# A fused attention and FFN layer: the last half batch split into single tiles, and work of the first batch moved between ScalarE and VectorE

## The chip, the cores and the metric

One core of one Trainium2 chip. The metric is the device time of one execution of the whole kernel in microseconds, the median of several runs. Each engine has its own program and runs it strictly in order; the programs meet only at semaphores.

## The reference

The input x is 4 batches of 512 tokens with 256 features in bf16. With 16 heads of 16 features and 704 hidden features the reference computes

```python
x = x + attn(layernorm(x))         # qkv = x @ W_qkv + b_qkv, scores / 4, causal mask, softmax, @ V, @ W_out + b_out
x = x + ffn(layernorm(x))          # down(silu(gate(x)) * up(x)), each a product with (wq - 128) * scale
```

The weights wq_gate, wq_up and wq_down come as int32 values of 0 to 31. The output is float32.

## The kernel before, in words

**Units.** A unit m is one tile of 128 queries with four heads of one batch: 4 batches x 4 tiles x 4 groups of heads = 64 units. The causal mask makes a tile qt need 128 x (qt + 1) keys, so units have 128, 256, 384 or 512 columns for each head. A batch is done in two halves of eight units: first tiles 0 and 3 in turn, then tiles 1 and 2 in turn. Halves are numbered c = 0 to 7; half c holds the units 8c to 8c + 7.

**Slots.** Every engine's program is one loop over slots n = 0 to 89. In slot n PE computes the scores of unit n, ScalarE copies them out of PSUM to `probs`; VectorE takes the maximum of unit n - 2 in four steps (`maximum`) and subtracts it (`subtract_max`), ScalarE takes the exponential of unit n - 3, VectorE sums unit n - 5 (`sum_exponentials`) and divides it (`divide_by_sum`), the SP queue issues the DMA that transposes it, and PE multiplies unit n - 8 with V (`head_products`). For tile 0 the subtraction is ScalarE's (L390).

**After attention.** What follows a half is put into slots 8c + HALF_SLOT (L77): ScalarE copies the products of the half out (`heads_out`, 8c + 16), PE transposes them (OT, + 17), multiplies with W_out (W, + 18), VectorE adds bias and residual and starts the second norm in two slots (`add_bias_out`, `add_residual`, `second_norm`, "res", + 19 and + 20), ScalarE centres and scales, PE transposes the result (FT, + 21). The FFN has six hidden tiles, one a slot: `gate_up` on PE from + 22 (12 matmuls of 256 queries), `gate_tanh` on ScalarE one slot later, `gate` and `hidden` on VectorE two slots later, `down` on PE from + 25, and `finish` on VectorE at + 32. OT, W, FT and the projections of the next batch share one PSUM bank and are done in one fixed order (`MIX`).

**Order inside a slot** decides who waits behind whom. On PE: scores, mixed steps (OT, W, FT), gate_up, down, and last head_products of unit n - 8. On VectorE: first fold of the maximum, `add_bias_out`, `gate`, sum, second fold, `add_residual`, `hidden`, third fold, norm statistics, half of the division, maximum, `finish`, the rest of the division, subtraction. On ScalarE: scores out, `heads_out`, norm scale, mixed steps, tanh, exponential.

**One accumulator for the FFN's output.** All halves accumulate `down` in the same PSUM tile `ps_y`, so the first down matmul of half c waits until `finish(c - 1)` has read it:

```python
                if t == 0:
                    pe.wait_ge(wd_ready, 2)
                    if c > 0:
                        pe.wait_ge(y_done, c)
```

**First batch.** Beside it the int32 weights are prepared. ScalarE writes wq - 128 as float32 (two passes, slot 0) and three bf16 parts of each matrix (slots 1, 4, 7; L413); between them VectorE subtracts each part from what is left (`rests`, slots 3 and 6; L631). ScalarE subtracts 128 from the down weights (slot 6), VectorE scales them (slot 9). For batches 1 to 3 ScalarE centres and scales the first norm.

Of the kernel before, what the change touches and what calls it, by code (L numbers as in the profile page):

```python
# [5 lines left out]
def preln_attention_ffn(nc, x, w_qkv, b_qk, b_v, w_out, b_out, wq_gate, wq_up, wq_down, s_gate, s_gate_rest,  # L6
# [11 lines left out]
    B, S, D = x.shape  # L18
# [11 lines left out]
    C = 2 * B  # L30
# [10 lines left out]
    TILES = ((0, 3), (1, 2))  # L41
# [6 lines left out]
    PAIR_COLS = GH * P * 6  # L48
# [5 lines left out]
    LAST = N + LAG_PV + 18  # L54

    def unit(m):

        b, r = divmod(m, U)
        i, j = divmod(r, UH)
        return b, i, j // 2, TILES[i][j % 2]  # L60

    def width(m):
        return P * (unit(m)[3] + 1)


    small0 = [sum(unit(k)[3] == 0 for k in range(m)) for m in range(N + 1)]

    bank0 = [0]
    for m in range(N):
# [10 lines left out]
    KEYS_SLOT = {0: QKV_SLOT["K0"] + 2, 1: QKV_SLOT["K1"] + 3}  # L80
    MIX = [(-1, name, 0) for name in QKV]
    MIX += sorted([(U * b + QKV_SLOT[name], name, b + 1) for b in range(B - 1) for name in QKV] +
                  [(UH * c + HALF_SLOT[name], name, c) for c in range(C) for name in ("OT", "W", "FT")])
# [5 lines left out]
    def half_at(n, name, steps=1):  # L89

        for c in range(C):
            k = n - UH * c - HALF_SLOT[name]
            if 0 <= k < steps:
                return c, k
        return None

    with ExitStack() as ctx:
# [42 lines left out]
        probs = sb("probs", [P, PAIRS, PAIR_COLS], bf16)  # L140
# [63 lines left out]
        w_whole = sem("w_whole")  # L204
        w_rest = sem("w_rest")
        wd_whole = sem("wd_whole")
# [9 lines left out]
        def unit_cols(m):  # L216

            first = 0 if m % 2 == 0 else GH * 2 * P
            return probs[:, m // 2 % PAIRS, first:first + GH * width(m)]
# [11 lines left out]
        def gate_up_bank(c, t):  # L231
            return ps_f[:, (HT * c + t) % 2, :].rearrange("p (j s) -> p j s", j=2)
# [10 lines left out]
        def _(sp):  # L243
# [14 lines left out]
            def store(c):  # L258
                b, i = divmod(c, 2)
                sp.wait_ge(y_done, c + 1)  # L260
                lo, hi = TILES[i]
                sp.dma_start(out[b].rearrange("(t p) d -> p t d", p=P)[:, lo:hi + 1:hi - lo, :],
                             y_out[:, c % 2, :, :]).then_inc(stored[c % 2], 16)
# [14 lines left out]
            for n in range(LAST):  # L278
                b, r = divmod(n, U)
                if b < B - 1:  # L280
                    for t in range(2):
                        k = r - KEYS_SLOT[t]
                        if 0 <= k < 4:
                            if t == 0 and k == 0:
                                sp.wait_ge(zeroed, 2)
                            load_keys(b + 1, t, 2 * k, 2)
                if 0 <= n - LAG_SUM < N:
                    transpose_probs(n - LAG_SUM)
                if half_at(n, "y"):
                    store(half_at(n, "y")[0])  # L290
            for a in range(2):
                sp.wait_ge(stored[a], 16 * C // 2)

        @block.gpsimd
        def _(pool):
# [15 lines left out]
            for n in range(LAST):  # L311
# [3 lines left out]
                if half_at(n, "res", 2) and half_at(n, "res", 2)[1] == 1:  # L315
                    c = half_at(n, "res", 2)[0]
                    deviation(n2, c, HQ, B * QT + HQ * c)

        @block.scalar
        def _(act):  # L320
            def mix_out(name, at):
# [8 lines left out]
                elif name == "OT":  # L330
                    done = nc.scalar.copy(oT[:, at % 2, :, :].rearrange("p k s -> p (k s)"), ps_t[:, 0:KT * HALF])
                elif name == "W":
                    done = nc.scalar.copy(p_sb[:, at % 2, :, :], ps_x[:, :].rearrange("p (t d) -> p t d", t=HQ))
                elif name == "FT":
                    done = nc.scalar.copy(x1T[:, at % 2, :, :].rearrange("p k s -> p (k s)"), ps_t[:, 0:KT * HALF])
# [5 lines left out]
            def heads_out(c):  # L341
                act.wait_ge(unit_done, UH * (c + 1))
                nc.scalar.copy(o_all[:, c % 2, :, :], ps_o[:, :, :]).then_inc(o_out, 1)  # L343

            def scores_to_sbuf(m):
                qt = unit(m)[3]
                w = HEADS_PER_BANK[qt] * width(m)
                if m >= 2 * PAIRS:
                    act.wait_ge(in_probsT[(m - 2 * PAIRS) % XQ], 16 * ((m - 2 * PAIRS) // XQ + 1))
# [5 lines left out]
            def exponentials(m):  # L355
                if unit(m)[3] == 0:
# [6 lines left out]
            def norm_centre(sems, k, tiles, t0, b0, which):  # L363
# [5 lines left out]
            def norm_scale(sems, k, tiles, t0, b0, which):  # L369
                act.wait_ge(sems["centred"], tiles * (k + 1))  # L370
# [7 lines left out]
            def first_norm(b, step):  # L378
                step(n1, b, QT, QT * b, lambda t: QT * b + t, 0)

            def second_norm(c, step):
                b, i = divmod(c, 2)
                step(n2, c, HQ, B * QT + HQ * c, lambda t: QT * b + TILES[i][t], 1)

# [8 lines left out]
            def gate_tanh(c, t):  # L393
                k = HT * c + t
                act.wait_ge(gu_ready, k + 1)
                if k >= 2:
                    act.wait_ge(gated_done, k - 1)
                nc.scalar.activation(tanh_g[0:HP[t], k % 2, :], gate_up_bank(c, t)[0:HP[t], 0, :], ACT.Tanh,  # L398
                                     scale=half_gate[0:HP[t], t:t + 1]).then_inc(tanh_done, 1)

            def whole_weights(n):
                for j, (src, whole, dst) in enumerate(((wg_i, wg_f, wg), (wu_i, wu_f, wu))):
                    if n == 0:
                        if j == 0:
                            act.wait_ge(in_ffn, 16 * 4)
                        nc.scalar.activation(whole, src[:, :, :], ACT.Copy, bias=-ZERO_POINT).then_inc(w_whole, 1)
                    for part, slot in enumerate((1, 4, 7)):
                        if n == slot:
                            if part == 0:
                                act.wait_ge(w_whole, j + 1)  # L410
                            else:
                                act.wait_ge(w_rest, 2 * (part - 1) + j + 1)
                            nc.scalar.copy(dst[:, part, :, :], whole).then_inc(w_whole, 1)  # L413
                if n == 6:
                    nc.scalar.activation(wd[:, 0:HT - 1, :], wd_i[:, 0:HT - 1, :], ACT.Copy,
                                         bias=-ZERO_POINT).then_inc(wd_whole, 1)
                    nc.scalar.activation(wd[0:HP[-1], HT - 1, :], wd_i[0:HP[-1], HT - 1, :], ACT.Copy,
                                         bias=-ZERO_POINT).then_inc(wd_whole, 1)
# [10 lines left out]
            for n in range(LAST):  # L429
# [3 lines left out]
                if half_at(n, "heads_out"):  # L433
                    heads_out(half_at(n, "heads_out")[0])
                if b < B - 1 and r == NORM1_SLOT + 2:
                    first_norm(b + 1, norm_scale)
                if half_at(n, "FT") and half_at(n, "FT")[0] < C - 1:
                    second_norm(half_at(n, "FT")[0], norm_scale)
                for name, at in mix_at(n):
                    mix_out(name, at)  # L440
                if half_at(n - 1, "gate", HT):
                    gate_tanh(*half_at(n - 1, "gate", HT))
                if 0 <= n - LAG_EXP < N:
                    exponentials(n - LAG_EXP)
                if b < B - 1 and r == NORM1_SLOT + 1:
                    first_norm(b + 1, norm_centre)
                if half_at(n + 1, "FT") and half_at(n + 1, "FT")[0] < C - 1:
                    second_norm(half_at(n + 1, "FT")[0], norm_centre)
                whole_weights(n)

        @block.vector
        def _(dve):
            def norm_stats(sems, k, tiles, t0, b0):
# [3 lines left out]
            def norm_variance(sems, k, tiles, t0):  # L457
                dve.wait_ge(sems["stat"], tiles * (k + 1))
# [3 lines left out]
            def norm_round(sems, k, tiles, t0):  # L462
                dve.wait_ge(sems["var"], tiles * (k + 1))
# [10 lines left out]
            def norm_centre(sems, k, tiles, t0, b0, which):  # L474
# [8 lines left out]
            def norm_scale(sems, k, tiles, t0, b0, which):  # L483
                dve.wait_ge(sems["centred"], tiles * (k + 1))
# [7 lines left out]
            def first_norm(b, phase):  # L492
                t0, at = QT * b, lambda t: QT * b + t
                if phase == 0:
                    norm_stats(n1, b, QT, t0, at)
                elif phase == 1:
                    norm_variance(n1, b, QT, t0)
                elif phase == 2:
                    norm_round(n1, b, QT, t0)
                elif phase == 3:  # L500
                    norm_eps(n1, b, QT, t0)
                    if b == 0:
                        norm_centre(n1, b, QT, t0, at, 0)
                elif phase == 4:
                    norm_invert(n1, b, QT, t0)
                elif b == 0:
                    norm_scale(n1, b, QT, t0, at, 0)

            def second_norm(c, phase):
                b, i = divmod(c, 2)  # L510
                t0, at = B * QT + HQ * c, lambda t: QT * b + TILES[i][t]
                if phase == 0:
                    dve.wait_ge(x1_ready, c + 1)
                    norm_stats(n2, c, HQ, t0, at)
                elif phase == 1:
                    norm_variance(n2, c, HQ, t0)
                elif phase == 2:
                    norm_round(n2, c, HQ, t0)
                elif phase == 3:
                    norm_eps(n2, c, HQ, t0)  # L520
                    if c == C - 1:
                        norm_centre(n2, c, HQ, t0, at, 1)
                elif phase == 4:
                    norm_invert(n2, c, HQ, t0)
                elif c == C - 1:
                    norm_scale(n2, c, HQ, t0, at, 1)

            def add_bias_out(c):
                dve.wait_ge(x_read, USE["W", c] + 1)
                p = p_sb[:, c % 2, :, :]  # L530
                nc.vector.tensor_tensor(p, p, bias_out[:, :].unsqueeze(1).to_broadcast([P, HQ, D]), ALU.add).then_inc(p_biased, 1)

            def add_residual(c):
                b, i = divmod(c, 2)
                dve.wait_ge(p_biased, c + 1)
                lo, hi = QT * b + TILES[i][0], QT * b + TILES[i][1]
                v = x_sb[:, lo:hi + 1:hi - lo, :]
# [359 lines left out]
```

## Time and profile before

| | |
|---|---|
| median of 3 runs | 365.55 us (364.26 to 367.39) |
| the profiled execution, as timed | 365.08 us |
| its span in the trace | 363.3 us |
| busy in the span: PE, VectorE, ScalarE, GpSimd | 241.2, 320.7, 265.8, 15.2 us |
| mean granted clock of TensorE | 0.845 of full speed |

The span runs from the first to the last instruction; 1.78 us of the timed execution lie around it. PE is TensorE, PEld its weight loads, DVE is VectorE, ACT is ScalarE, POOL is GpSimd. The granted clock is 1.00 at 2.4 GHz and 0.5 at 1.2 GHz.

### The profile page before, as it was taken

The numbers are of one execution on the slowest core, as the hardware profiler recorded it, in microseconds if no ns is written. First come the engines' busy times: TensorE is split into PE (matmuls) and PEld (weight loads), VectorE is DVE, ScalarE is ACT, GpSimd is POOL, SyncE is SP. The second block draws the span as 40 slices with busy tenths as digits, with TensorE's granted clock in tenths as the row PEclk, the third lists the DMA queues.
The fourth block names the chain that finished last, engine by engine and source line by source line (L and its number), as shares of the span: only waits on it lengthen the run. The fifth ranks groups of instructions, "written<-read, shape, count | busy, mean of one in ns | idle before, by whom it ended". The sixth has DMA issues, their size and how long they took to land.

```text
span 363.3 us, 6562 instructions
## 1 busy us (share of the span) xinstructions
PE 241.2 (66%) x2050; PEld 169.8 (47%) x2064; DVE 320.7 (88%) x1523; ACT 265.8 (73%) x475; POOL 15.2 (4%) x22
## 2 busy tenths in 40 slices
PE   0645454646249675948768785678587855679996
PEld 0312122424116564736546674456355644557874
DVE  5656999999998999998997999999989999993642
ACT  1499999985998987749989887857979678253220
POOL 6010000000100000001000000000000000000000
PEclk9975656675666998789969896999799989899999
DMA  6700044463444443424234443443545335443000
GB/s 185 266 20 1 18 81 80 81 117 71 91 74 83 80 80 63 91 48 104 55 62 79 110 80 70 94 102 61 73 73 103 72 60 101 94 82 76 0 31 29
DMA packets 93155, 28.55 MB, mean 79 GB/s; under 512 B 85888, under 2 KB 92608, under 8 KB 93120
## 3 DMA queue, kind: packets, MB, share of 16 engines
q1 hardware_dynamic: 92096, 27.87, 37.3%
q10 hardware_dynamic: 1024, 0.27, 0.4%
q8 instruction: 16, 0.26, 0.3%
q14 instruction: 19, 0.16, 0.1%
HBM read 4.00 MB, written 2.10 MB: 17 GB/s over the span
## 4 chain that ended last, share of the span: by engine, by line
DVE 54%; ACT 22%; PE 16%; issue 4%; DMA 1%; POOL 0%; SPq 0%; ACTq 0%; DVEq 0%
DVE folded_sum L596 12%; DVE probs L609 9%; DVE probs L587 8%; ACT probs L353 7%; PE ps_f L815 6%; PE ps_y L828 5%; DVE fold_b L573 3%; DVE hid L623 3%; DVE top L581 3%; ACT xn L374 3%; DVE gated L617 3%; ACT probs L361 3%; ACT centred L366 2%; DVE fold_c L576 2%; DVE stats L455 2%
## 5 line engine op out<-in xcount | busy, mean ns | idle before, releaser
L783 PE MATMUL ps_s<-k_alone,q_dense 128*128 128x128 bf16 (+3 forms) x254 | 69.9, 353 | 64.4 <-ACT probs L353 63.0
L353 ACT CAST probs<-ps_s 128x512 bf16<-128x512 f32 (+1 forms) x176 | 85.4, 559 | 33.9 <-PE ps_s L786 27.2
L361 ACT ACTIVATE probs<-probs 128x512 bf16<-128x512 bf16 (+1 forms) x64 | 82.0, 1281 | 6.2 <-DVE probs L587 5.7
L596 DVE SCALAR_TENSOR_TENSOR folded_sum<-probs 128x64 bf16<-128x64 bf16 (+3 forms) x256 | 67.3, 316 | 2.4 <-ACT probs L361 2.4
L783 PEld LDWEIGHTS ps_s<-k_alone,q_dense 128*128 128x128 bf16 x256 | 26.7, 110 | 91.2 <-ACT probs L353 80.0
L609 DVE TENSOR_SCALAR probs<-probs,rtotal 128x128 bf16<-128x128 bf16 (+3 forms) x256 | 64.2, 292 | 0.0
L815 PE MATMUL ps_f<-x1T,wg 128*128 128x256 bf16 (+1 forms) x288 | 42.9, 289 | 28.3 <-DVE hid L623 28.2
L828 PE MATMUL ps_y<-wd_i,hid 128*128 128x256 f32 (+1 forms) x192 | 56.6, 424 | 0.0
L587 DVE TENSOR_SCALAR probs<-probs,top 128x512 bf16<-128x512 bf16 (+2 forms) x192 | 47.9, 310 | 0.0
L815 PEld LDWEIGHTS ps_f<-x1T,wg 128*128 128x128 bf16 (+1 forms) x288 | 27.5, 105 | 40.5 <-DVE hid L623 34.4
L786 PE MATMUL ps_s<-mask,ident 128*128 128x128 bf16 x192 | 45.4, 246 | 0.3 <-issue 0.2
L815 PE MATMUL ps_f<-x1T,wu 128*128 128x256 bf16 (+1 forms) x288 | 42.0, 285 | 0.0
L828 PEld LDWEIGHTS ps_y<-wd_i,hid 128*128 128x128 f32 (+1 forms) x192 | 36.1, 207 | 7.3 <-issue 3.4
L398 ACT ACTIVATE tanh_g<-ps_f,half_gate 128x256 f32<-128x256 f32 (+1 forms) x48 | 24.0, 500 | 16.6 <-PE ps_f L815 16.6
L617 DVE SCALAR_TENSOR_TENSOR gated<-tanh_g,ps_f 128x256 f32<-128x256 f32 (+1 forms) x48 | 19.8, 412 | 16.9 <-ACT tanh_g L398 16.9
L800 PEld LDWEIGHTS ps_o<-v_all,probsT 128*128 128x128 bf16 x640 | 26.8, 102 | 12.4 <-issue 4.8
L815 PEld LDWEIGHTS ps_f<-x1T,wu 128*128 128x128 bf16 (+1 forms) x288 | 30.0, 104 | 4.0
L800 PE MATMUL ps_o<-v_all,probsT 128*128 128x16 bf16 x640 | 26.8, 173 | 2.1 <-ACT o_all L343 2.1
L298 POOL TENSOR_TENSOR dev<-veps,half 128x2 bf16<-128x2 bf16 (+1 forms) x12 | 9.9, 829 | 326.6 <-DVE minus_mean L471 326.6
L623 DVE SCALAR_TENSOR_TENSOR hid<-gated,both,ps_f 128x256 f32<-128x256 f32 (+1 forms) x48 | 22.6, 472 | 0.4
L786 PEld LDWEIGHTS ps_s<-mask,ident 128*128 128x128 bf16 x192 | 20.6, 107 | 0.8 <-issue 0.8
L390 ACT ACTIVATE probs<-probs,minus_top 128x128 bf16<-128x128 bf16 x64 | 20.9, 427 | 0.0
(89 smaller groups left out, 316.7 us busy)
## 6 DMA issues: line engine op xcount, KB each, us to landing
out<-y_out SPq DMA_DIRECT2D x8, 256.0 KB, 2.8
k_alone<-k_dense SPq DMA_DIRECT2D x64, 16.0 KB, 1.8
probsT<-probs SPq DMA_TRANSPOSE x64, 3.7
x_sb<-in_x SPq DMA_DIRECT2D x1, 768.0 KB, 8.9
wg_i<-in_wq_gate SPq DMA_DIRECT2D x1, 704.0 KB, 8.7
wu_i<-in_wq_up SPq DMA_DIRECT2D x1, 704.0 KB, 8.3
wd_i<-in_wq_down SPq DMA_DIRECT2D x1, 640.0 KB, 8.3
wqkv<-in_w_qkv SPq DMA_DIRECT2D x1, 384.0 KB, 6.4
```

The lines of the kernel that those rows point to most:

```text
L353: nc.scalar.copy(unit_cols(m)[:, w * i:w * (i + 1)], ps_s[:, k % RING, 0:w]).then_inc(scores_out, 1)
L361: nc.scalar.activation(unit_cols(m), unit_cols(m), ACT.Exp, scale=SCALE).then_inc(exp_done, 1)
L587: done = nc.vector.tensor_scalar(v, v, top[:, m % U, h:h + 1], None, ALU.subtract)
L596: done = nc.vector.scalar_tensor_tensor(folded_sum[:, h, 0:w], v[:, 0:w], 1.0, v[:, w:2 * w], ALU.mult, ALU.add, accum_out=total[:, m % U, ...
L609: done = nc.vector.tensor_scalar(v, v, rtotal[:, m % U, h:h + 1], None, ALU.mult)
L617: nc.vector.scalar_tensor_tensor(gated[0:HP[t], k % 2, :], tanh_g[0:HP[t], k % 2, :], 1.0, gate_up_bank(c, t)[0:HP[t], 0, :], ALU.add, ALU ...
L623: nc.vector.scalar_tensor_tensor(hid[0:HP[t], c % 2, t, :], gated[0:HP[t], k % 2, :], both[0:HP[t], t:t + 1], gate_up_bank(c, t)[0:HP[t], ...
L783: done = nc.tensor.matmul(bank[:, w * j:w * (j + 1)], q_dense[:, b % 2, h // 8, P * qt:P * qt + P], k_alone[:, b % 2, h, 0:w], start=(qt > ...
L786: done = nc.tensor.matmul(bank[:, w * (j + 1) - P:w * (j + 1)], ident[:, :], mask[:, 0, :], start=False, stop=True)
L800: done = nc.tensor.matmul(ps_o[:, TILES[i].index(qt), f:f + HD], probsT[:, m % XQ, (qt + 1) * h + kb, :], v_all[:, QT * b + kb, f:f + HD], ...
L815: done = nc.tensor.matmul(gate_up_bank(c, t)[0:h, j, :], w[:, p // KT, p % KT, P * t:P * t + h], x1T[:, c % 2, p % KT, :], start=(p == 0), ...
L828: done = nc.tensor.matmul(ps_y[:, q, :], hid[0:h, c % 2, t, P * q:P * q + P], wd[0:h, t, :], start=(t == 0 and q == 0), stop=(t == HT - 1) ...
```

## The change

1. The last half batch (tiles 1 and 2 of batch 3) becomes two parts: part 7 is tile 2 with all four groups of heads (units 56 to 59), part 8 is tile 1 (units 60 to 63). There are nine parts, C = 9. Each of the two has its own projection, norm and FFN of 128 queries, and does two hidden tiles in one job, three jobs in all. Their FFN output accumulates in banks of `ps_s` that the scores have left; parts 0 to 6 still use `ps_y`.
2. What follows parts 5 to 8 gets a table of slots, `LAST_SLOT`. For part 5 the FFN starts at slot 60 instead of 62 and down at 63 instead of 65; for part 6 at 67 instead of 70 and 69 instead of 73, with tanh, gate and hidden in the slot of gate_up itself. `finish` of part 4 stays in slot 64, that of part 5 goes from 72 to 69, that of part 6 from 80 to 75. The loop has 82 slots instead of 90. VectorE centres and scales the second norm of part 6 too (before: of the last half alone).
3. The ring of `probs` places the last eight units by their widths.
4. Beside the first batch: the first part of the bf16 weights is written from the int32 values at once, and the third by VectorE's subtraction itself, so ScalarE has four weight passes instead of eight; the down weights are shifted and scaled in one VectorE instruction each, so ScalarE's two are gone; VectorE centres and scales the first norm of batch 1, and subtracts the maximum of batch 0's tile 0 units. VectorE waits for all weights before its loop.

```diff
+    PART = [(b, tiles) for b in range(B) for tiles in ((0, 3), (1, 2))][:-1] + [(B - 1, (2,)), (B - 1, (1,))]
+    C = len(PART)
+    NQ = [len(tiles) for _, tiles in PART]
+    FIRST = [G * sum(NQ[:c]) for c in range(C + 1)]
+    JOBS = [[(t,) for t in range(HT)] if nq == HQ else [(t, t + 1) for t in range(0, HT, 2)] for nq in NQ]
...
-    LAST = N + LAG_PV + 18
+    LAST = N + LAG_PV + 10
...
+    def sub_on_act(m):
+        return unit(m)[3] == 0 and m >= U
...
+    LAST_SLOT = {C - 4: {"heads_out": 56, "OT": 56, "W": 57, "res": 58, "FT": 60, "gate": 60, "down": 63, "y": 69},
+                 C - 3: {"heads_out": 64, "OT": 64, "W": 65, "res": 65, "FT": 67, "gate": 67, "down": 69, "y": 75},
+                 C - 2: {"heads_out": 68, "OT": 68, "W": 69, "res": 69, "FT": 72, "gate": 73, "down": 75, "y": 78},
+                 C - 1: {"heads_out": 73, "OT": 73, "W": 74, "res": 74, "FT": 76, "gate": 76, "down": 78, "y": 81}}
+
+    def slot_of(c, name):
+        return LAST_SLOT[c][name] if c in LAST_SLOT else FIRST[c] + HALF_SLOT[name]
+
+    def jobs_at(n, name, late=0):
+
+        at = [(c, n - slot_of(c, name) - (late if c < C - 3 else 0)) for c in range(C)]
+        return [(c, k) for c, k in at if 0 <= k < len(JOBS[c])]
...
+        def y_bank(c):
+
+            return ps_y[:, :, :] if c < C - 2 else ps_s[:, c - (C - 2), 0:D].rearrange("p (q d) -> p q d", q=1)
...
-            def whole_weights(n):
+            def weight_parts(n):
...
                     if n == 0:
...
+                        nc.scalar.activation(dst[:, 0, :, :], src[:, :, :], ACT.Copy, bias=-ZERO_POINT).then_inc(w_parts, 1)
+                    if n == 4:
+                        act.wait_ge(w_rest, j + 1)
+                        nc.scalar.copy(dst[:, 1, :, :], rest).then_inc(w_parts, 1)
...
+            def gate(c, job):
+
+                dve.wait_ge(tanh_done, HT * c + JOBS[c][job][-1] + 1)
...
+                    if part == 0:
+                        nc.vector.scalar_tensor_tensor(rest, src[:, :, :], -ZERO_POINT, w[:, 0, :, :], ALU.add,
+                                                       ALU.subtract).then_inc(w_rest, 1)
+                    else:
+                        nc.vector.tensor_tensor(w[:, 2, :, :], rest, w[:, 1, :, :], ALU.subtract).then_inc(w_rest, 1)
...
+            dve.wait_ge(in_ffn, 16 * 4)
...
+            def down(c, job):
+
+                for t in JOBS[c][job]:
+                    pe.wait_ge(hid_ready, HT * c + t + 1)
+                    if t == 0:
+                        pe.wait_ge(wd_ready, 2)
+                        if c < C - 2 and c > 0:
+                            pe.wait_ge(y_done, c)
+                        if c >= C - 2:
+                            pe.wait_ge(scores_out, bank0[N])
```

## Rows read from the trace of the kernel before

**Rows 1.** The page's 40 slices: busy tenths, and the granted clock of TensorE.

```profile
PE   0645454646249675948768785678587855679996
DVE  5656999999998999998997999999989999993642
PEclk9975656675666998789969896999799989899999
```

**Rows 2.** Windows: start:end, length, busy us of each engine, clock, DMA share, GB/s.

```profile
18.00:60.00 42.00, 19.09 (x87) 8.27 (x87) 33.68 (x129) 41.08 (x66) 1.01 (x1) 0.64 0.21 39
60.00:84.00 24.00, 14.79 (x152) 9.32 (x151) 24.00 (x126) 19.89 (x37) 0.00 (x0) 0.64 0.45 88
```

**Rows 3.** VectorE's four longest waits from 18 to 60 us: total, times, longest.

```profile
DVE folded_sum L596 <- ACT probs L361: 2.4, 1, 2.4
DVE fold_a L567 <- ACT probs L353: 2.0, 2, 1.3
DVE wg_i L631 <- ACT wg L413: 1.7, 1, 1.7
DVE rdev L481 <- POOL dev L298: 1.1, 1, 1.1
```

**Rows 4.** Groups by shape: busy us, mean ns of one, idle before them.

```profile
L476 DVE TENSOR_SCALAR centred<-x_sb,mean_r 128x256 bf16<-128x256 bf16 x6 | 1.3, 279 | 0.0
L488 DVE TENSOR_SCALAR xn<-centred,rdev 128x256 bf16<-128x256 bf16 x6 | 2.0, 391 | 0.2
L609 DVE TENSOR_SCALAR probs<-probs,rtotal 128x128 bf16<-128x128 bf16 x64 | 12.9, 243 | 0.0
L596 DVE SCALAR_TENSOR_TENSOR folded_sum<-probs 128x192 bf16<-128x192 bf16 x64 | 18.9, 349 | 0.0
L596 DVE SCALAR_TENSOR_TENSOR folded_sum<-probs 128x128 bf16<-128x128 bf16 x64 | 14.7, 282 | 0.0
L617 DVE SCALAR_TENSOR_TENSOR gated<-tanh_g,ps_f 128x256 f32<-128x256 f32 x40 | 16.5, 414 | 15.6 <-ACT tanh_g L398 15.6
L623 DVE SCALAR_TENSOR_TENSOR hid<-gated,both,ps_f 128x256 f32<-128x256 f32 x40 | 18.9, 472 | 0.3
```

**Rows 5.** Timeline around slots 63 to 67: start, length, instruction, idle before.

```profile
304.70 0.55 PE L800 MATMUL ps_o<-v_all,probsT 128*128 128x16 bf16 x16
...
309.28 1.30 PE L815 MATMUL ps_f<-x1T,wg 128*128 128x256 bf16 x6 [4.03 <-DVE hid L623]
...
310.19 0.68 DVE L646 TENSOR_TENSOR y_out<-ps_y,x_sb 128x512 f32<-128x512 f32 x1
...
315.73 1.03 PE L828 MATMUL ps_y<-wd_i,hid 128*128 128x256 f32 x4
...
317.54 0.59 ACT L333 CAST p_sb<-ps_x 128x512 bf16<-128x512 f32 x1 [3.09 <-PE ps_x L751]
...
319.53 0.41 DVE L531 TENSOR_TENSOR p_sb<-p_sb,bias_out 128x512 bf16<-128x512 bf16 x1
```

**Rows 6.** Timeline at half speed: the four down matmuls of one hidden tile.

```profile
185.85 2.02 PE L828 MATMUL ps_y<-wd_i,hid 128*128 128x256 f32 x4
```

**Rows 7.** Timeline of the tail.

```profile
328.72 0.81 PE L815 MATMUL ps_f<-x1T,wg 128*128 128x256 bf16 x6
...
342.87 0.48 DVE L488 TENSOR_SCALAR xn<-centred,rdev 128x256 bf16<-128x256 bf16 x2
...
344.64 0.82 PE L815 MATMUL ps_f<-x1T,wg 128*128 128x256 bf16 x6
...
356.00 3.92 PE L828 MATMUL ps_y<-wd_i,hid 128*128 128x256 f32 x16
359.96 0.69 DVE L646 TENSOR_TENSOR y_out<-ps_y,x_sb 128x512 f32<-128x512 f32 x1 [2.42 <-PE ps_y L828]
```

**Rows 8.** Windows of the tail, as in group 2.

```profile
328.00:345.00 17.00, 16.47 (x147) 13.38 (x146) 8.65 (x28) 5.16 (x11) 0.73 (x1) 1.00 0.17 40
345.00:360.00 15.00, 14.69 (x99) 11.40 (x96) 6.03 (x14) 2.83 (x6) 0.00 (x0) 1.00 0.05 19
```

More of the change, by code:

```diff
@@ L216, in unit_cols @@
         def unit_cols(m):
[L218 to L219 removed]
+            first = RING_AT[m] * GH * P
+            return probs[:, first:first + GH * width(m)]
         def unit_heads(m):
@@ new lines, in hidden @@
+            def hidden(c, job):
+                for t in JOBS[c][job]:
+                    k = HT * c + t
+                    dve.wait_ge(gated_done, k + 1)
+                    nc.vector.scalar_tensor_tensor(hid[0:HP[t], c % 2, t, 0:P * NQ[c]], gated[0:HP[t], k % 2, 0:P * NQ[c]],
+                                                   both[0:HP[t], t:t + 1], gate_up_bank(c, job, t, 1), ALU.mult,
+                                                   ALU.mult).then_inc(hid_ready, 1)
+            def rests(part):
+                for j, (src, rest, w) in enumerate(((wg_i, wg_f, wg), (wu_i, wu_f, wu))):
+                    dve.wait_ge(w_parts, 2 * part + j + 1)
+                    if part == 0:
+                        nc.vector.scalar_tensor_tensor(rest, src[:, :, :], -ZERO_POINT, w[:, 0, :, :], ALU.add,
+                                                       ALU.subtract).then_inc(w_rest, 1)
+                    else:
+                        nc.vector.tensor_tensor(w[:, 2, :, :], rest, w[:, 1, :, :], ALU.subtract).then_inc(w_rest, 1)
@@ L676, in _ @@
                     first_norm(b + 1, 2 * norm1)
+                if n == NORM1_SLOT + 2:
+                    first_norm(1, 5)
                 if res:
                     add_bias_out(res[0]) if res[1] == 0 else second_norm(res[0], 2)
-                if gu:
-                    gate(*gu)
+                for job in gates:
+                    gate(*job)
                 if has_old:
@@ L688, in _ @@
                     add_residual(res[0]) if res[1] == 0 else second_norm(res[0], 3)
-                if gu:
-                    hidden(*gu)
+                for job in gates:
+                    hidden(*job)
                 if n in (3, 6):
@@ L715, in _ @@
                     divide_by_sum(old, (2, 3))
-                if has_new and unit(new)[3] > 0:
+                if has_new and not sub_on_act(new):
                     subtract_max(new)
@@ L819, in down @@
[L819 to L831 removed]
+                    pe.wait_ge(hid_ready, HID0[k - 1])
@@ new lines, in gate_up @@
+                for t in JOBS[c][job]:
+                    h = HP[t]
+                    for j, w in enumerate((wg, wu)):
+                        for p in range(PARTS * KT):
+                            done = nc.tensor.matmul(gate_up_bank(c, job, t, j), w[:, p // KT, p % KT, P * t:P * t + h],
+                                                    x1T[:, c % 2, p % KT, 0:cols], start=(p == 0),
+                                                    stop=(p == PARTS * KT - 1))
+                done.then_inc(gu_ready, 1)
@@ new lines, in down @@
+            def down(c, job):
+                for t in JOBS[c][job]:
+                    pe.wait_ge(hid_ready, HT * c + t + 1)
[5 more added lines that the diff above has]
+                            pe.wait_ge(scores_out, bank0[N])
+                    h = HP[t]
+                    for q in range(NQ[c]):
+                        done = nc.tensor.matmul(y_bank(c)[:, q, :], hid[0:h, c % 2, t, P * q:P * q + P], wd[0:h, t, :],
+                                                start=(t == 0 and q == 0), stop=(t == HT - 1), skip_group_check=True)
+                    if t == HT - 1:
+                        done.then_inc(y_ready, 1)
@@ L845, in _ @@
                     mix_in(name, at)
-                if half_at(n, "gate", HT):
-                    gate_up(*half_at(n, "gate", HT))
-                if half_at(n, "down", HT):
-                    down(*half_at(n, "down", HT))
+                for job in jobs_at(n, "gate"):
+                    gate_up(*job)
+                for job in jobs_at(n, "down"):
+                    down(*job)
                 if 0 <= n - LAG_PV < N:
```

307 lines of the change are left out of this document (141 added, 166 removed).

## The prediction

> **What bounds the kernel now.** I read the slices first [rows 1]. VectorE is at 9 tenths from slice 5 to slice 35, so up to about 327 us the kernel goes at VectorE's pace; in the last four slices VectorE falls to 6, 4 and 2 while PE shows 9. So there are three stretches. In the first, from 18 to 60 us, the windows show ScalarE busy for 41.08 of 42 us and VectorE for 33.68 [rows 2]: ScalarE binds, and VectorE has 8.3 us of idle time, whose longest pieces are waits for ScalarE's work [rows 3]. From 60 to 84 us VectorE is busy for 24.00 of 24.00 us [rows 2], and it stays so nearly throughout until the softmax is over. In the tail, from 328 to 360 us, PE is busy for 31.2 of 32 us at full clock [rows 8]: two FFNs, of halves 6 and 7, one behind the other. Time is to be had in the first stretch by taking work from ScalarE, in the middle only by taking work from VectorE, and in the tail by starting half 6's FFN earlier. The change tries the first and the third.
>
> **First batch.** ScalarE loses four weight passes, two for the down weights, eight norm instructions and sixteen subtractions, some 15 us; it stops being the bound, so the gain is read on VectorE. VectorE's weight instructions keep their number and length of input. Added on it are four centrings at 0.279, four scalings at 0.391 and 16 subtractions of 128 columns, which I cost at the division's 0.243 [rows 4]; instructions of one engine overlap by about 0.07 each, so 4 x 0.21 + 4 x 0.32 + 16 x 0.17 = 4.9 us. Of the 8.3 us of idle time 3.4 would be left to gain if every wait went. The wait for `deviation` (1.1) is covered by the centring only for 0.8, and the last projection copies and the first scores keep some 0.5. I take **2.65 us** gained, from 1 (VectorE still waits, or the new forms run slower than those they replace) to 3.4. VectorE's new wait for all weights I cost at nothing: ScalarE, which needs the same weights just as VectorE's loop begins, shows no wait for them. From 60 us on VectorE had no idle time, so this lead is carried, not enlarged.
>
> **Part 5's down product now waits for part 4's finish.** This is the step I give most weight. `finish(4)` stays in slot 64, late in VectorE's slot. `down(5, 0)` moves from slot 65 to slot 63 and waits for it. Before, the wait was always satisfied a slot ahead; now PE stands in slot 63 until late in VectorE's slot 64. Behind it in PE's order are head_products(55), which part 6's `heads_out` needs, then in slot 64 OT(6), gate_up(5, 4), down(5, 1), head_products(56), and in slot 65 W(6). And VectorE begins its slot 65 with `add_bias_out(6)`, which waits for W(6): it was in slot 67.
> Call Y the time at which `finish(4)` ends. Before it was 310.87 [rows 5]. VectorE reaches it 2.65 earlier by the first batch; later by two more gate/hidden pairs (slots 62 and 63; 0.414 + 0.472 less overlaps, 0.72 a pair [rows 4]), 1.45; and later by the order of units: two of units 56 to 59 are now 384 wide instead of 256, at 4 x (0.349 - 0.282) = 0.27 each in the sum [rows 4] and about as much again in division, subtraction and folds, 1.2. Y = 310.9.
> From Y on, PE and ScalarE in their order: down 0.9 (1.03 less the overlap [rows 5]), head_products 0.55 [rows 5], `heads_out` 0.6 (a copy like that of p_sb at 0.59 [rows 5]), OT 0.4, gate_up 1.4, down 0.9, head_products 0.45, W 0.5, p_sb 0.6, and five hand-overs of 0.05: **6.6 us at full clock**. In this trace PE idled for 4.03 us in slot 64 and the next six matmuls took 1.30 us [rows 5], against 0.81 when it had been busy [rows 7]; the gate_up of one tile then takes 2.6 us instead of 1.3, and four down matmuls at half clock 2.02 instead of 1.03 [rows 5, 6]. PE will have idled as long before Y, so the other end is 9.1 us. I take the middle, 7.8. VectorE has other work for 1.25 us of it (half a division, a subtraction); the rest, **6.5 us** (5.3 to 7.9), it stands still.
> The Trainium skill, "TensorE: Matmul & The Clock Gate", section "HAM oscillation — how this bites in real kernels", says that idle gaps of PE bring the clock down to half again and that every burst after such a gap starts slow; the trace agrees with its 4.03 us gap. By that rule the 9.1 stands alone and the stall is 7.9 us, 1.4 more than I take.
>
> **Up to part 6's FFN.** `add_bias_out(6)` thus starts at 310.9 + 7.8 = 318.7. What is left of VectorE's slot 65 (bias, gate, sum of a 256 wide unit, residual, hidden, statistics, division, maximum and subtraction of unit 63) is 5.6 us, slot 66 up to the scaling 3.2: 327.5. From the start of that scaling to the first gate_up were 1.77 us in the tail before, from its end about 1.3 [rows 7]. So part 6's FFN starts at 328.8; before it was 328.72 [rows 7]. All of the lead is eaten by the stall; without the stall it would start at 322.3.
>
> **The tail.** Before, from 328.72 to the end of the last `finish` (359.96 + 0.69) were 31.9 us [rows 7]. After, from the start of gate_up(6, 0), PE's work: six gate_up of 256 queries at 1.3, 7.8; for parts 7 and 8, 144 matmuls of 128 columns at 0.055 (half of the 0.11 from start to start at 256, of which six take 0.82 with the last one's end [rows 7]), 7.9; down of two tiles of part 5, of six tiles of part 6 and of twelve half tiles at 0.44, 12.2; head_products 1.45, OT, W and FT of the two parts 1.0. Sum 30.3, hardly other than before: splitting saves PE nothing. Then the waits, which I worked out slot by slot:
> - down(6, 0) in slot 69 waits for `finish(5)` in VectorE's slot 69. That stands behind gate(6, 2), whose tanh needs gate_up(6, 2) of the same PE slot, add_residual(7), hidden and statistics: 3.0 us in which PE has nothing.
> - FT(8) in slot 76 waits for part 8's norm, two slots of VectorE that now hold the gates of part 7 in lock step with PE: 2.75, and 0.55 for the copy x1T behind it.
> - heads_out and OT of parts 7 and 8, between matmuls of the same slot, 0.9.
> - the last hidden tiles of 128 queries 0.2.
> The last `finish` has 256 columns: 0.45. Together 30.3 + 7.4 + 0.45 = **38.1 us**, 6.2 more than before. The store at the end is half as long, -0.25. One of the two 3 us gaps may again bring half clock: 0 to 2.6, I take 0.8.
> The Trainium skill, "VectorE: DVE Perf Modes", section "The TRN2 errata — SBUF-src ops pay a fixed extra latency per instruction", says that many small tiles pay a fixed cost each. The rows show it: 128 columns take 0.282 and 192 take 0.349 [rows 4], so some 0.15 is paid whatever the width. That speaks against 24 half-width gates and hiddens in place of 12, but VectorE is not the bound there except before FT(8), where it is in my sum.
>
> **Sum.** 363.3 + (328.8 - 328.72) + 6.2 - 0.25 + 0.8 = 370.1 us of span. With the 1.78 us around it 371.9, and the median of the runs stands 0.47 above the profiled execution: 372.4, forecast as **372**.
>
> **The rivals.**
> - The waits for `finish` are hidden (0.17). It is so if PE reaches down(5, 0) only about when VectorE ends slot 64, and VectorE has slack at `add_bias_out(6)`. Against it: gate_up was released by hidden of the same VectorE slot and PE idled 4.03 us behind it [rows 5], so PE is early. For it: W(6) had been ready 1.4 us before `add_bias_out` [rows 5]. Then FT(6) comes 5.7 us earlier and the 3 us before down(6, 0) go as well: 372.4 - 5.7 - 3.0 = 363.7, within 1% of before.
> - Faster (0.08): the tail's other waits melt too. The place is PE's slots 69 to 78; it decides if part 6's FFN starts before about 324 us and PE from there on is as full as in group 8, 31 us to the last `finish`. Then 322.3 + 31.5, 2.4 for the store and 2.25 around the span and to the median: 358.5.
> - VectorE remains held in the first batch (0.1): the moved 4.9 us meet its waits in the same slots, nothing is gained, and with the clock at half in the stall: 372.4 + 2.65 + 1.4 = 376.5.
> - That the split does not do what it says is excluded for the work, but not for the time: PE's tail is as long, as above.
>
> **How the numbers follow.** A measurement of this kernel can tell about 1% from no change: faster is under 361.9, slower over 369.2. The forecast's own mechanism, with one or both waits on `finish` decisive, has 0.65, nearly all of it slower; the rival above it 0.1. I put 0.73 on slower, 0.19 on no change, 0.08 on faster. The forecast's bounds (first batch -0.75 to +1.65, stall -1.2 to +1.4, tail clock -0.8 to +1.8, tail waits -2 to +1) give 368 to 376; to hold 8 in 10 the range goes down into the first rival: 365 to 376.
>
> **What the changed profile would show.** VectorE's waits: a wait of `add_bias_out` for ScalarE's p_sb of 5 to 8 us near 311 to 319 us. PE's waits: down behind the y_out line twice, 5 us and 3 us. FT(6) at about 327.6. At 60 us VectorE should be one subtraction and one sum further (2.65 us), and its waits for ScalarE between 18 and 60 nearly gone. In the tail, about 38 us from the first gate_up of part 6. The prediction is wrong if VectorE passes slot 65 with a wait under 2 us, or if PE is full from 322 us on.

## The result and the profile after

The changed kernel takes 378.76 us (378.38 to 379.83, 4 runs) against 366.31 us before (364.26 to 367.39, 4 runs): ratio 1.035, 95% interval 1.030 to 1.041, 12.5 us slower. The forecast was 372, 365 to 376: the sign and the place were right, but the forecast rise was half of the measured one. The profiled execution took 378.64 us, its span 376.6.

The page's slices of the changed kernel answer to [rows 1]:

```profile
PE   0663545453677759486778775767686848687977
DVE  5799999999999999999979999999899892965342
PEclk9967866556669998899698989996998895698989
```

VectorE is at 9 from slice 2 on nearly throughout (the first slice is slice 0), as was hoped for. But at slice 33 (311 to 320 us) it falls to 2, with the clock at 5, in the middle of what had been its full stretch. Windows of the changed kernel (as in group 2), the first two beside [rows 2]:

```profile
18.00:60.00 42.00, 19.89 (x126) 9.73 (x127) 41.19 (x168) 32.57 (x49) 1.05 (x1) 0.72 0.24 44
60.00:84.00 24.00, 12.74 (x122) 7.79 (x121) 24.00 (x130) 16.51 (x27) 0.00 (x0) 0.57 0.52 93
311.00:321.00 10.00, 8.05 (x56) 5.95 (x56) 1.64 (x7) 3.09 (x6) 0.00 (x0) 0.57 0.29 67
```

From 18 to 60 us VectorE is busy for 41.19 instead of 33.68 us and ScalarE for 32.57 instead of 41.08: the two have changed places. From 311 to 321 VectorE works for 1.64 of 10 us. The waits from 290 us on, VectorE's and then PE's, say what each engine waited for (total, times, longest):

```profile
DVE gated L662 <- ACT tanh_g L446: 22.9, 13, 4.2
DVE p_sb L571 <- ACT p_sb L378: 8.4, 1, 8.4
```

```profile
PE ps_y L886 <- DVE y_out L694: 7.4, 2, 4.7
```

y_out is what `finish` writes; before, PE never waited for it in this stretch. The timeline gives the chain, of VectorE, PE and ScalarE in turn; PE's goes on into the tail:

```profile
310.73 0.68 DVE L694 TENSOR_TENSOR y_out<-ps_y,x_sb 128x512 f32<-128x512 f32 x1
...
321.02 0.43 DVE L571 TENSOR_TENSOR p_sb<-p_sb,bias_out 128x512 bf16<-128x512 bf16 x1 [8.38 <-ACT p_sb L378]
```

```profile
311.55 2.05 PE L886 MATMUL ps_y<-wd_i,hid 128*128 128x256 f32 x4 [4.72 <-DVE y_out L694]
313.39 0.62 PE L851 MATMUL ps_o<-v_all,probsT 128*128 128x16 bf16 x16
314.78 0.59 PE L808 MATMUL ps_x<-ident,o_all 128*128 128x128 bf16 x4 [0.77 <-ACT o_all L390]
315.15 1.49 PE L869 MATMUL ps_f<-x1T,wg 128*128 128x256 bf16 x6
316.43 1.49 PE L869 MATMUL ps_f<-x1T,wu 128*128 128x256 bf16 x6
317.71 1.92 PE L886 MATMUL ps_y<-wd_i,hid 128*128 128x256 f32 x4
319.42 0.49 PE L851 MATMUL ps_o<-v_all,probsT 128*128 128x16 bf16 x12
319.77 0.60 PE L802 MATMUL ps_x<-wout,oT 128*128 128x256 bf16 x4
...
323.75 1.49 PE L869 MATMUL ps_f<-x1T,wg 128*64 128x256 bf16 x6 [3.38 <-DVE hid L669]
...
331.52 0.83 PE L869 MATMUL ps_f<-x1T,wg 128*128 128x256 bf16 x6 [0.68 <-ACT x1T L382]
...
342.27 1.10 PE L886 MATMUL ps_y<-wd_i,hid 128*128 128x256 f32 x4 [2.63 <-DVE y_out L694]
343.21 0.35 PE L851 MATMUL ps_o<-v_all,probsT 128*128 128x16 bf16 x8
343.41 1.44 PE L869 MATMUL ps_f<-x1T,wg 128*128 128x256 bf16 x6
...
362.19 0.27 PE L808 MATMUL ps_x<-ident,xn 128*128 128x128 bf16 x2 [1.98 <-DVE xn L528]
...
364.62 2.02 PE L886 MATMUL ps_s<-wd_i,hid 128*128 128x256 f32 x4
```

```profile
314.05 0.59 ACT L390 CAST o_all<-ps_o 128x512 bf16<-128x512 f32 x1 [7.66 <-PE ps_o L851]
...
320.40 0.59 ACT L378 CAST p_sb<-ps_x 128x512 bf16<-128x512 f32 x1 [3.10 <-PE ps_x L802]
```

Read it from `finish(4)` (310.73): PE has stood idle for 4.72 us and starts down(5, 0) at once. Then come, one behind the other, head_products(55), ScalarE's `heads_out` (o_all), OT(6), gate_up(5, 4), down(5, 1), head_products(56), W(6) and the copy to p_sb, and only then `add_bias_out(6)` at 321.02, 9.6 us after `finish(4)` ended. Six gate_up matmuls take 1.49 us there, 0.82 at full clock. The same happens on a smaller scale at 342.27 (down(6, 0), idle 2.63, then 1.44 for six) and behind FT(8). There is a fourth gap between them, 3.38 us ahead of the last gate_up of part 5 at 323.75, behind which six matmuls take 1.49 us too.

### The profile page after: what moved, and what is told of

It is laid out like the page before. It is cut to its first block, busy times and chain, and to the rows that moved or that the text cites. A ratio compares the mean times of both kernels' runs of the same rounds, so it can differ in the third digit from the quotient of the medians.

```text
span 376.6 us, 6757 instructions
## 1 busy us (share of the span) xinstructions
PE 249.7 (66%) x2136; PEld 175.0 (46%) x2136; DVE 327.6 (87%) x1571; ACT 250.9 (67%) x451; POOL 15.7 (4%) x23
## 4 chain that ended last, share of the span: by engine, by line
DVE 54%; PE 24%; ACT 17%; issue 3%; DMA 1%; POOL 1%; ACTq 0%; DVEq 0%
DVE folded_sum L638 11%; PE ps_f L869 10%; DVE probs L651 8%; DVE probs L629 7%; PE ps_y L886 6%; ACT probs L400 5%; DVE fold_b L612 3%; DVE top L620 3%; DVE hid L669 3%; DVE gated L662 3%; ACT probs L408 2%; ACT xn L421 2%; DVE stats L495 2%; DVE fold_c L615 2%; PE ps_s L886 2%
## 5 line engine op out<-in xcount | busy, mean ns | idle before, releaser
L408 ACT ACTIVATE probs<-probs 128x512 bf16<-128x512 bf16 (+2 forms) x64 | 81.8, 1278 | 17.0 <-DVE probs L629 15.9
L869 PE MATMUL ps_f<-x1T,wg 128*128 128x256 bf16 (+3 forms) x324 | 47.2, 289 | 26.5 <-DVE hid L669 24.6
L886 PE MATMUL ps_y<-wd_i,hid 128*128 128x256 f32 (+1 forms) x168 | 53.1, 445 | 7.4 <-DVE y_out L694 7.4
L869 PE MATMUL ps_f<-x1T,wu 128*128 128x256 bf16 (+3 forms) x324 | 46.5, 286 | 0.0
L662 DVE SCALAR_TENSOR_TENSOR gated<-tanh_g,ps_f 128x256 f32<-128x256 f32 (+3 forms) x54 | 20.2, 384 | 27.1 <-ACT tanh_g L446 27.1
L446 ACT ACTIVATE tanh_g<-ps_f,half_gate 128x256 f32<-128x256 f32 (+3 forms) x54 | 24.8, 470 | 28.4 <-PE ps_f L869 28.4
L869 PEld LDWEIGHTS ps_f<-x1T,wu 128*128 128x128 bf16 (+1 forms) x324 | 33.1, 110 | 4.9
L342 POOL TENSOR_TENSOR dev<-veps,half 128x2 bf16<-128x2 bf16 (+2 forms) x13 | 10.5, 807 | 344.5 <-DVE minus_mean L511 344.5
L669 DVE SCALAR_TENSOR_TENSOR hid<-gated,both,ps_f 128x256 f32<-128x256 f32 (+3 forms) x54 | 23.3, 441 | 0.1
L638 DVE DVE_READ_ACCUMULATOR folded_sum<-probs 128x1 bf16 x256 | 20.9, 82 | 0.0
```

The lines of the kernel that those rows point to most:

```text
L408: nc.scalar.activation(unit_cols(m), unit_cols(m), ACT.Exp, scale=SCALE).then_inc(exp_done, 1)
L638: done = nc.vector.scalar_tensor_tensor(folded_sum[:, h, 0:w], v[:, 0:w], 1.0, v[:, w:2 * w], ALU.mult, ALU.add, accum_out=total[:, m % U, ...
L662: nc.vector.scalar_tensor_tensor(gated[0:HP[t], k % 2, 0:P * NQ[c]], tanh_g[0:HP[t], k % 2, 0:P * NQ[c]], 1.0, gate_up_bank(c, job, t, 0), ...
L669: nc.vector.scalar_tensor_tensor(hid[0:HP[t], c % 2, t, 0:P * NQ[c]], gated[0:HP[t], k % 2, 0:P * NQ[c]], both[0:HP[t], t:t + 1], gate_up_ ...
L869: done = nc.tensor.matmul(gate_up_bank(c, job, t, j), w[:, p // KT, p % KT, P * t:P * t + h], x1T[:, c % 2, p % KT, 0:cols], start=(p == 0 ...
L886: done = nc.tensor.matmul(y_bank(c)[:, q, :], hid[0:h, c % 2, t, P * q:P * q + P], wd[0:h, t, :], start=(t == 0 and q == 0), stop=(t == HT ...
```

## The experiments

Each ratio is to runs of the kernel before on the same chip, with its 95% interval. The median of before was 366.4 to 367.2 us in them. A gain from one experiment to another is the difference of two medians, and these were not all taken on one chip; where the two ratios make another figure of it, that stands in brackets.

**e1, the first-batch part alone.** The changed kernel with eight halves, the old slots, one accumulator and the loop of 90 slots; what is left is part 4 of the change.

```diff
-    PART = [...][:-1] + [(B - 1, (2,)), (B - 1, (1,))]
+    PART = [(b, tiles) for b in range(B) for tiles in ((0, 3), (1, 2))]
-    LAST_SLOT = {C - 4: {...}, C - 3: {...}, C - 2: {...}, C - 1: {...}}
+    LAST_SLOT = {}
```

> The first-batch part of the change alone, halves, slots and FFN as before. Theory (the first batch gains, the tail loses): VectorE's finish of part 3 came 3.7 us earlier in the changed kernel, and nothing behind it is changed here, so 3.5 us less than before, some 363. Rival (the lead is illusory, PE's tail does not start earlier because PE or the clock sets it): within 1 us of before.

Measured 363.96 us, 0.991 (0.988 to 0.995): 3.3 us gained and kept to the end. So the rest of the change costs some 15 us (16). This kernel is faster than both.

**e2, part 5 in a bank of its own; all slots as changed.**

```diff
         def y_bank(c):
+            if c == C - 4:
+                return ps_s[:, 2, :].rearrange("p (q d) -> p q d", q=HQ)
...
-                        if c < C - 2 and c > 0:
-                            pe.wait_ge(y_done, c)
-                        if c >= C - 2:
+                        if c in range(1, C - 4):
+                            pe.wait_ge(y_done, c)
+                        if c == C - 3:
+                            pe.wait_ge(y_done, C - 4)
+                        if c >= C - 2 or c == C - 4:
                             pe.wait_ge(scores_out, bank0[N])
```

> The changed kernel with part 5's FFN accumulated in a bank that the scores have left, so that neither down(5, 0) nor down(6, 0) waits for the finish of the part before; all slots as in the changed kernel. Theory A (the wait on the shared accumulator makes both stalls): VectorE's 8.4 us wait at add_bias_out(6) falls under 2.5, PE's 4.7 and 2.6 us waits for y_out are gone, and with the half clock behind them 10 to 12 us go: 367 to 369. Rival B (W in the same slot as res is too early whatever down does): the wait at add_bias_out stays over 5 us and no more than 5 us are gained.

Measured 366.78 us, 0.998 (0.995 to 1.001). Twelve microseconds (13.6) go with one bank. VectorE's timeline, and then PE's first down of part 5, which now follows its gate_up directly, and the first gate_up of part 6:

```profile
311.73 0.68 DVE L696 TENSOR_TENSOR y_out<-ps_y,x_sb 128x512 f32<-128x512 f32 x1
...
314.56 0.43 DVE L573 TENSOR_TENSOR p_sb<-p_sb,bias_out 128x512 bf16<-128x512 bf16 x1 [0.91 <-ACT p_sb L380]
...
362.48 0.42 DVE L696 TENSOR_TENSOR y_out<-ps_s,x_sb 128x256 f32<-128x256 f32 x1 [1.01 <-PE ps_s L890]
```

```profile
307.67 1.03 PE L890 MATMUL ps_s<-wd_i,hid 128*128 128x256 f32 x4
...
324.61 0.83 PE L871 MATMUL ps_f<-x1T,wg 128*128 128x256 bf16 x6 [0.68 <-ACT x1T L384]
```

W in the slot of res costs 0.91 us of waiting, not 8.38: rival B falls. That this kernel is still no faster than before is the tail: part 6's FFN starts at 324.61 instead of e1's 327.45, but from there to the end of the last `finish` it is 38.3 us, in e1 31.9.

**e3, only the first wait taken away**: `finish(4)` in slot 62.

```diff
+        if (c, name) == (C - 5, "y"):
+            return 62
```

> The changed kernel with finish(4) in slot 62 instead of 64: only the first of the two waits goes, down(6, 0) still waits for finish(5). Theory A: the wait at add_bias_out(6) falls under 3 us, about 7 us are gained, 371 to 372.5, with a new wait of about 1 us of VectorE for ps_y in slot 62; the difference to the kernel with both waits gone prices the second one, 3 to 4 us. Rival B: under 3 us gained.

Measured 374.02 us, 1.019 (1.013 to 1.025): 4.7 us (6.0) gained, less than the 7 expected. The wait at `add_bias_out(6)` is 2.9 us, and a new one of 1.6 us for ps_y arose in slot 62, behind which VectorE's softmax work queued. The second wait (down(6, 0), 2.63 us in the trace of e3 too, here with full clock behind it) and what the early finish costs make up the 7 us to e2, together with the half clock behind a new gap of 3.33 us at 307.99; the runs don't divide it.

**e4, both waits kept and PE kept busy through its gaps.**

```diff
+    WARM = (42, 24, 18)
...
+            def warm(count):
+                for i in range(count):
+                    nc.tensor.matmul(ps_x[:, 0:HALF], ident[:, :], xnT[:, 0, 0:HALF], start=True, stop=True)
...
+                        if c == C - 4:
+                            warm(WARM[0])
+                        if c == C - 3:
+                            pe.wait_ge(x_read, USE["W", C - 2] + 1)
+                            warm(WARM[1])
                         if c < C - 2 and c > 0:
                             pe.wait_ge(y_done, c)
...
+                if (name, at) == ("FT", C - 1):
+                    warm(WARM[2])
```

> The changed kernel with both waits kept, and 42, 24 and 18 extra matmuls of 256 columns on PE (their results are overwritten unread) ahead of down(5, 0), down(6, 0) and FT(8), where PE stands idle. Theory C (about half of the unforeseen loss is the half clock behind these gaps): the chain from finish(4) to add_bias_out(6) falls from 9.6 to 6.6 us and 5 to 6 us are gained in all, 373. Rival D (the gaps are what costs, the clock little): less than 1.5 us gained, or time lost to the extra matmuls.

Measured 372.24 us, 1.015 (1.009 to 1.021): 6.5 us (7.4) gained by doing more work. PE's timeline:

```profile
307.27 4.75 PE L879 MATMUL ps_x<-xnT,ident 128*128 128x256 bf16 x42
312.07 1.13 PE L898 MATMUL ps_y<-wd_i,hid 128*128 128x256 f32 x4
...
314.57 0.82 PE L872 MATMUL ps_f<-x1T,wg 128*128 128x256 bf16 x6
...
328.77 0.83 PE L872 MATMUL ps_f<-x1T,wg 128*128 128x256 bf16 x6 [0.68 <-ACT x1T L383]
```

`finish(4)` ended at 312.01 and `add_bias_out(6)` began at 318.30: 6.3 us, where I had worked out 6.6 for full clock. Part 6's FFN starts at 328.77; the forecast had 328.8. The 3.38 us gap ahead of part 5's last gate_up was not filled and has half clock behind it here too; what that costs no run shows.

**e7, part 5 early and nothing else of the tail.** e1 with part 5's line of `LAST_SLOT` and the shared accumulator.

> The first-batch part, and of the rest only part 5's earlier slots (OT 56, W 57, res 58, gate from 60, down from 63, finish 69) with the one shared accumulator; half 6 and the unsplit half 7 keep their slots. Theory A with its second half (the wait for finish(4) hurts because W(6) and res are both in slot 65): PE waits 4 to 5 us for y_out at down(5, 0) here too, but add_bias_out(6) comes in slot 67, two slots of VectorE later, so its wait is under 2 us and the time is that of the first-batch part alone, 363 to 365. Rival (the wait of PE costs by itself, through head_products and the clock): 3 us or more slower than the first-batch part alone.

Measured 365.87 us, 0.999 (0.995 to 1.003). PE waits 4.73 us at down(5, 0) as in the changed kernel, and VectorE does not wait at `add_bias_out(6)`, two slots later (it waits 2.06 us for a tanh behind the stall):

```profile
309.71 2.05 PE L878 MATMUL ps_y<-wd_i,hid 128*128 128x256 f32 x4 [4.73 <-DVE y_out L688]
...
327.79 0.59 PE L802 MATMUL ps_x<-ident,xn 128*128 128x128 bf16 x4 [3.62 <-ACT xn L415]
...
329.05 1.46 PE L863 MATMUL ps_f<-x1T,wg 128*128 128x256 bf16 x6 [0.37 <-ACT x1T L376]
```

The wait alone does not make the loss of 12 us; it is the wait with OT and W drawn forward behind it. Yet 2.9 us of e1's gain are gone. The trace names a second loss: with part 5 done early PE has nothing ahead of FT(6), idles 3.62 us, and begins half 6's FFN at half clock (1.46 us for six, line three).

**e10, e7 with 42 extra matmuls ahead of down(5, 0) and 32 ahead of FT(6)** (`warm` as in e4).

> The kernel with only part 5 early (0.999 of before), with 42 extra matmuls on PE ahead of down(5, 0) and 32 ahead of FT(6), where PE idles 3.6 us and then runs half 6's first two gate_up at half clock. Theory C (of its 2.9 us over the first-batch part alone, 2.5 are that half clock): 0.992 to 0.994 of before. Rival (VectorE's two earlier gate and hidden pairs, 1.5 to 2 us before the end of the softmax, are the cost and the clock is not): 0.997 to 1.000.

Measured 363.25 us, 0.991 (0.987 to 0.994): 2.6 us (3.1) less than e7 and as fast as e1. Both gaps are filled here, so part of it is the first one's: `add_bias_out(6)` starts at 319.36 us, in e7 at 320.38. That VectorE's two early pairs cost nothing is not shown by this: e11 below, which is e1 with its own gap filled, has 362.3 us, and the two can't be told apart.

```profile
323.01 3.65 PE L808 MATMUL ps_x<-xnT,ident 128*128 128x256 bf16 x32
...
327.75 0.83 PE L869 MATMUL ps_f<-x1T,wg 128*128 128x256 bf16 x6 [0.39 <-ACT x1T L376]
```

**e5, the last half batch not split**, parts 5 and 6 early (part 6's down and `finish` one slot later than in e2), parts 5 and 7 in banks of `ps_s`. There are eight parts again, so C - 2 is part 6:

```diff
-                 C - 2: {"heads_out": 68, "OT": 68, "W": 69, "res": 69, "FT": 72, "gate": 73, "down": 75, "y": 78},
-                 C - 1: {"heads_out": 73, "OT": 73, "W": 74, "res": 74, "FT": 76, "gate": 76, "down": 78, "y": 81}}
+                 C - 2: {"heads_out": 64, "OT": 64, "W": 65, "res": 65, "FT": 67, "gate": 67, "down": 70, "y": 76},
+                 C - 1: {"heads_out": 72, "OT": 72, "W": 73, "res": 73, "FT": 76, "gate": 76, "down": 78, "y": 84}}
```

> The first-batch part, parts 5 and 6 in the changed kernel's early slots (down(6) from 70), part 5 and part 7 accumulated in banks that the scores have left, and the last half batch NOT split: 256 queries in one FFN, its FT at slot 76. Against the split kernel with its own bank (366.8). Theory S (splitting loses, since part 8's norm stands in lock step with part 7's gates and PE runs at half clock after the gap ahead of FT(8)): 363 to 365. Rival (splitting hides the second part's projection and norm, unsplit PE has to wait longer ahead of FT(7)): 367 or more.

Measured 366.82 us, 1.000 (0.997 to 1.004), against 0.998 with the split (e2): theory S falls. Split or not is the same to what these runs can tell.

**e6, FT(8) and what follows one slot later than in e2**, so that down(7, 1) fills PE's gap (slots 77, 77, 79 and 82 for FT, gate, down and y).

> The changed kernel with part 5 in a bank of its own, and what follows FT(8) one slot later, so that PE does down(7, 1) ahead of FT(8) and not behind it. Theory (the gap of 2.0 us at FT(8) and the half clock behind it are real cost): the gap falls to about 1 us and 1 to 2 us are gained on 366.8. Rival (the chain through part 8's norm sets the end, whatever PE does meanwhile): within 0.7 us of 366.8.

Measured 365.19 us, 0.9965 (0.994 to 0.999). The gap fell from 1.98 to 1.12 us, and each group of six matmuls behind it (128 columns) from 0.82 to 0.51 us. By the medians it is 1.6 us less than e2, as expected, but the two were taken on different chips: by the ratios it is 0.5, and the intervals overlap. A gain is not shown.

**e12, e2 with 18 extra matmuls in that gap.**

> The changed kernel with part 5 in a bank of its own (0.998 of before), with 18 extra matmuls ahead of FT(8): the gap of 2 us stays, the half clock behind it goes. If the clock is the cost, as much as with down(7, 1) put into the gap (0.9965) or a little more: 0.994 to 0.996. If the gap is, 0.998.

Measured 365.66 us, 0.998 (0.995 to 1.001): no gain that shows. In the traces from FT(8) to the end of the last `finish` are 10.6 us here, at full clock, and 12.1 in e2; that these 1.5 us reach the measured time is not shown.

**e8, half 6 alone earlier**, in a bank of its own:

```diff
+    LAST_SLOT = {C - 2: {"heads_out": 64, "OT": 64, "W": 65, "res": 66, "FT": 68, "gate": 68, "down": 71, "y": 78},
+                 C - 1: {"heads_out": 72, "OT": 72, "W": 73, "res": 74, "FT": 76, "gate": 76, "down": 79, "y": 86}}
```

> The first-batch part, part 5 at its old slots, and half 6 alone one to two slots earlier (OT 64, W 65, res 66, FT 68, gate 68, down 71) in a bank that the scores have left, the unsplit half 7 behind it one slot earlier (FT 76). Theory E (what costs beside the two waits is part 5's FFN pulled ahead of the last softmax units: VectorE has 1.5 us more before the end of the softmax and PE has nothing left for the gap before half 6): here part 5 stays, so no loss against the first-batch part alone, and half 6's FFN starts 2 to 3 us earlier: 361 to 363.5, the fastest so far. Rival (any earlier slot of half 6 costs VectorE what it brings PE): 364 to 366.

Measured 365.55 us, 0.999 (0.997 to 1.001): theory E falls, the time is the rival's. PE of e1 and then of e8: first gate_up of half 6, head_products(63), FT(7):

```profile
327.45 0.82 PE L863 MATMUL ps_f<-x1T,wg 128*128 128x256 bf16 x6
...
331.43 0.45 PE L845 MATMUL ps_o<-v_all,probsT 128*128 128x16 bf16 x12
...
342.23 0.38 PE L802 MATMUL ps_x<-ident,xn 128*128 128x128 bf16 x4
```

```profile
325.19 0.83 PE L864 MATMUL ps_f<-x1T,wg 128*128 128x256 bf16 x6 [0.68 <-ACT x1T L377]
...
334.90 0.45 PE L846 MATMUL ps_o<-v_all,probsT 128*128 128x16 bf16 x12
...
344.66 0.38 PE L803 MATMUL ps_x<-ident,xn 128*128 128x128 bf16 x4 [1.33 <-DVE xn L523]
```

Half 6 starts 2.3 us earlier, and its gate_up and down in slots 68 to 71 stand ahead of head_products(60 to 63): the last half's chain comes 3.5 us later, FT(7) 2.4. From FT(7) to the end of the last finish it is 17.1 us in both.

**e9, of the first-batch part only the weights**; norm and subtractions stay on ScalarE.

> Of the first-batch part only the fewer weight passes and the down weights; norm and subtractions stay on ScalarE. It takes 6 to 7 us of work from ScalarE, none is added to VectorE. If ScalarE sets the pace from 18 to 60 us, most of that is gained until VectorE binds: 3 to 4 us less than before, as much as the whole part brings. Rival (the norm and the subtractions moved bring about half of it): 1 to 2 us less than before.

Measured 363.78 us, 0.989 (0.983 to 0.996). The fewer passes alone bring as much as these runs can tell from the whole part. In the traces `finish(3)` starts at 271.61 us here and at 273.26 before. The traces with the whole first-batch part have it anywhere from 269.57 (the changed kernel) to 272.48 (e6), so they can't tell what the moved norm and subtractions add.

**e11, e1 with 36 extra matmuls ahead of gate_up(5, 2)**, where PE idles 4 us [rows 5].

> The first-batch part alone (0.991 of before) with 36 extra matmuls on PE ahead of gate_up(5, 2), where PE idles some 4 us in the kernel before and in this one and then runs at half clock from 308 to 316 us. If the half clock there reaches VectorE (its wait of 1.1 us for W(6) at add_bias_out(6)): 0.986 to 0.989. If VectorE sets the pace there anyhow: 0.990 to 0.992.

Measured 362.3 us, 0.989 (0.986 to 0.993), at the seam of the two expectations; it is the lowest median of all, but not told apart from e1, e9 and e10.

## Why the prediction was right in its cause and wrong in its size

- **Bounds and first batch.** Right. 2.65 us were forecast, e1 gained 3.3, and `finish(3)` starts 3.7 earlier in the changed trace (269.57 against 273.26). Not foreseen was that the fewer weight passes alone (e9) bring as much.
- **The wait for finish(4).** Right in place, order and start: Y was to be 310.9 and is 311.4. The lead of 3.7 had turned into -0.5 by then, 4.2 where I summed 2.65; two waits for tanh (0.41 and 0.64), which I had not seen, are part of it. e2 and e3 show the cause, e7 its second half: the stall needs W and res drawn forward as well.
- **The chain behind it.** "I take the middle, 7.8": wrong term, 9.6 measured, even over my upper end of 9.1. That end has room for one down at half clock; from start to start gate_up and both downs were slow, 2.56, 1.84 and 1.71 us against 1.31, 0.96 and 0.87 in e4. The row with 4.03 us of idle and half clock behind it [rows 5] said which end it would be. So did the rule of the Trainium skill ("TensorE: Matmul & The Clock Gate", "HAM oscillation — how this bites in real kernels"), that a burst behind an idle gap starts slow; the trace agrees behind this gap of 4.72 us. At full clock (e4) the chain is 6.3 against my 6.6.
- **Up to part 6's FFN.** 10.5 us from `add_bias_out(6)` against 10.1.
- **The tail.** This is the step that failed most: "One of the two 3 us gaps may again bring half clock: 0 to 2.6, I take 0.8". From gate_up(6, 0) to the last finish it is 374.47 - 331.52 = 42.95 us, where I had 38.1 + 0.8. Both gaps brought half clock (343.4 to 347 us, 364 to 367 us). With PE kept busy (e4) it is 368.30 - 328.77 = 39.5. That is 1.4 over my 38.1, and not by the waits: PE's in this stretch were 5.9 us in the changed kernel (0.55, 0.28, 2.63, 1.98, 0.46), where I had 7.2. It was PE's own work: in e4, from start to start, the 56 down matmuls take 13.7 us and the gate_up of parts 6 to 8 take 16.7, where I had 12.2 and 15.7. The rest, 3.4 us, is the clock, for which I took 0.8.
- **The sum.** Y +0.5, chain +1.8, next +0.4, tail +4.05, store -0.3, around the span +0.26: 6.7, which is 378.64 less the 371.9 forecast for the profiled execution. e4 prices the half clock behind the three filled gaps at 6.5 us. In my sum were 1.2 us of it in the stall and 0.8 in the tail, 2.0 in all; I treated it as a thing that might come or not. That e4's 372.24 is my forecast is luck: by my own sum a kernel with full clock would have been at 370.4.
- **The rivals.** "The waits are hidden" is what e2 makes true (366.8, forecast 363.7); the difference is again the tail, 38.3 us although the wait at down(6, 0) is gone. "Faster" never came near. Splitting: PE's work is nearly unchanged as said (in e4 the gate_up of the two parts takes 8.6 us, that of part 6, with as many queries, 8.1), and e5 against e2 shows no difference in time.

## What to carry to other kernels

When steps are drawn forward in a hand-made order of slots, check every resource that goes round: an accumulator whose reader keeps its old slot turns into a wait, and everything behind it on the waiting engine comes late, and with it whatever needs that work. A bank that another stage has left is the cheap way out. An idle gap of PE can cost twice, once as time and once as half clock for what follows, so price both when the profile already shows one such pair. And try the parts of a change one by one: here the part beside the first batch alone was faster than before, and the rest hid it.

## What the runs showed of the hardware that was not expected

Matmuls whose results nobody reads shortened the kernel: 84 of them saved 6.5 us (e4), 74 saved 2.6 us (e10 against e7). From 311 to 321 us the granted clock was 0.96 in e4 and 0.57 in the changed kernel.

In the changed kernel gaps of 4.72, 3.38, 2.63 and 1.98 us each had groups at half clock behind them. At a short gap it is not certain: behind the same 2.63 us ahead of down(6, 0) PE went on at full speed in e3 (0.82 us for six), behind 3.23 us at 311.83 in e11 too (0.83), and behind 1.90 us at 314.41 in the kernel before (0.83).
